# Causal attention: row maxima of two heads in one VectorE instruction over two PSUM banks, diagonal tiles masked by TensorE

### Which function is being tuned?

```python
x = x + layernorm(attn_a(layernorm(x)))        # x: 1 x 2048 x 256
x = x + layernorm(block_b(layernorm(x)))       # attention in segments of 128-wide heads, then 8 experts, top 2

def attn_a(x):                                 # 16 heads of 16
    q, k, v = rotary(x @ w_qkv)
    scores = q @ k.T / sqrt(16)
    scores = where(key <= query, scores, -inf) # causal over T = 2048
    return softmax(scores) @ v @ w_o
```

### What was edited?

A ring step for maxima now fills two neighbouring banks, one for each head of a stack, and one VectorE instruction reduces both. The ring serves these as two slots of two banks; all other users still take one bank. The diagonal of a stack is three steps: the first two query tiles (three blocks of 128 keys), the third (384 keys) and the fourth (512 keys). TensorE adds the mask to the one block of 128 that holds the diagonal, with two bf16 products of 64 rows for each head and query tile, and VectorE runs the plain reduction there too. `mx_a` has five entries a row instead of four and is filled once with the mask value. Whole tiles of a group come ahead of its diagonal and no longer wait for the new chunk's keys. The model that makes the order has the new steps and also counts GpSimd.

```diff
-PIECES = [(n, st, t, c, hh) for n, (i, g) in enumerate(GROUPS) for st in range(2) for t in range(TPC) for c in range(i + 1)
-          for hh in range(2)]
+WHOLE = [(t, c) for c in range(NC) for t in range(TPC)]
+EDGES = ("first_two", "third", "fourth")
+PAIRS = [(n, st, what) for n, (i, g) in enumerate(GROUPS) for st in range(2) for what in WHOLE[:i * TPC] + list(EDGES)]
+ENTRIES = NC + 1
+ENTRY = (0, 2, 1, 1)
 KINDS = (1, 0)
-RING_STEPS = ("piece", "maxima", "outputs", "rows", "rotate", "project")
-
-
-def piece_width(i, t, c):
-    return CH if c < i else (t + 1) * P
+RING_STEPS = ("pair", "maxima", "outputs", "rows", "rotate", "project")
+
+
+def pair_width(what):
+    return {"first_two": 3 * P, "third": 3 * P, "fourth": CH}.get(what, CH)
+
+
+def ring_places(steps):
+
+
+    bank, held, uses, place = 0, [None] * NRB, [0] * NRB, {}
+    for step in steps:
+        if step[0] not in RING_STEPS:
+            continue
+        size = 2 if step[0] == "pair" else 1
+        bank = (bank + bank % size) % NRB
+        before = sorted({held[b] for b in range(bank, bank + size)} - {None})
+        uses[bank] += 1
+        for b in range(bank, bank + size):
+            held[b] = (bank, uses[bank])
+        place[step] = (bank, uses[bank], before)
+        bank = (bank + size) % NRB
+    return place
...
-        mx = sb("mx_a", [P, 2, 4 * GH, NC])
-        masked = sb("masked_a", [P, NRB, CH], BF16)
+        mx = sb("mx_a", [P, 2, 4 * GH, ENTRIES])
...
+        def banks_of(step):
+            return ring[:, place[step][0]:place[step][0] + 2, :]
...
+                nc.gpsimd.memset(mx[:], NEG).then_inc(mx_set, 1)
+                pool.wait_ge(mx_set, 1)
...
-                    wait(pe, free(step), at[step] // NRB)
+                    for bank, uses in place[step][2]:
+                        pe.wait_ge(ring_free[bank], uses)
                     return bank_of(step)
 
-                def hide(block, hh):
+                def hide(block, hh, mask):
 
                     s = slice(hh * HR, (hh + 1) * HR)
                     for part in range(2):
-                        last = nc.tensor.matmul(block, pick[s, part, :], mask_k[s, part, :], start=False, stop=part == 1,
+                        last = nc.tensor.matmul(block, pick[s, part, :], mask[s, part, :], start=False, stop=part == 1,
                                                 skip_group_check=True)
                     return last
...
-                def piece(n, st, t, c, hh):
+                def pair(n, st, what):
 
                     i, g = GROUPS[n]
-                    step = ("piece", n, st, t, c, hh)
-                    if (st, t, c, hh) == (0, 0, 0, 0):
+                    step = ("pair", n, st, what)
+                    if (st, what) == (0, WHOLE[0] if i else EDGES[0]):
+                        pe.wait_ge(q_loaded[n % NQR], 64 * (n // NQR + 1))
+                    if (st, what) == (0, "first_two"):
                         pe.wait_ge(k_loaded[g], 64 * (i + 1))
-                        pe.wait_ge(q_loaded[n % NQR], 64 * (n // NQR + 1))
-                    bank = take(step)
-                    w = piece_width(i, t, c)
-                    wide = max(w, 2 * P)
-                    s = slice(hh * HR, hh * HR + TERMS)
-                    nc.tensor.matmul(bank[:, 0:wide], Q[s, n % NQR, st, t * P:(t + 1) * P], K[s, 2 * g + st, c * CH:c * CH + wide],
-                                     start=True, stop=True, skip_group_check=True).then_inc(filled(step), 1)
+                        if n == 0:
+                            pe.wait_ge(const_loaded, 16 * len(consts))
+                    take(step)
+                    banks = banks_of(step)
+
+                    def products(hh, t, out, c, wide, stop):
+                        s = slice(hh * HR, hh * HR + TERMS)
+                        return nc.tensor.matmul(banks[:, hh, out:out + wide], Q[s, n % NQR, st, t * P:(t + 1) * P],
+                                                K[s, 2 * g + st, c * CH:c * CH + wide], start=True, stop=stop, skip_group_check=True)
+
+                    if what == "first_two":
+                        for t in range(2):
+                            for hh in range(2):
+                                products(hh, t, t * P, i, 2 * P, False)
+                            for hh in range(2):
+                                last = hide(banks[:, hh, 2 * t * P:(2 * t + 1) * P], hh, mask_q)
+                    elif what in ("third", "fourth"):
+                        t = 2 if what == "third" else 3
+                        for hh in range(2):
+                            products(hh, t, 0, i, (t + 1) * P, False)
+                        for hh in range(2):
+                            last = hide(banks[:, hh, t * P:(t + 1) * P], hh, mask_q)
+                    else:
+                        t, c = what
+                        for hh in range(2):
+                            last = products(hh, t, 0, c, CH, True)
+                    last.then_inc(filled(step), 1)
...
-                def piece(n, st, t, c, hh):
-                    step = ("piece", n, st, t, c, hh)
-                    i = GROUPS[n][0]
+                def pair(n, st, what):
+                    step = ("pair", n, st, what)
+                    if (n, st, what) == PAIRS[0]:
+                        dve.wait_ge(mx_set, 1)
                     wait_filled(dve, step)
-                    top = mx[:, n % 2, (hh * 2 + st) * TPC + t, c:c + 1]
-                    w = piece_width(i, t, c)
-                    if c < i:
-                        nc.vector.tensor_reduce(top, bank_of(step)[:, 0:w], axis=AX.X, op=ALU.max).then_inc(free(step), 1)
-                        return
-                    if (n, st, t, hh) == (0, 0, 0, 0):
-                        dve.wait_ge(const_loaded, 16 * len(consts))
-                    nc.vector.tensor_tensor_reduce(masked[:, at[step] % NRB, 0:w], bank_of(step)[:, 0:w], mask_q[:, CH - w:CH], 1.0, NEG, ALU.add, ALU.max,
-                                                   top).then_inc(free(step), 1)
+                    scores = banks_of(step)[:, :, 0:pair_width(what)]
+                    halves = mx[:, n % 2, :, :].rearrange("p (hh r) e -> p hh (r e)", hh=2)
+                    if what == "first_two":
+                        scores = scores.rearrange("p hh (b k) -> p hh b k", k=P)
+                        e = st * TPC * ENTRIES + ENTRIES - 1
+                        top = halves[:, :, e:e + 3]
+                    else:
+                        t, entry = {"third": (2, 0), "fourth": (3, 0)}.get(what) or (what[0], ENTRY[what[0]] + what[1])
+                        e = (st * TPC + t) * ENTRIES + entry
+                        top = halves[:, :, e:e + 1]
+                    nc.vector.tensor_reduce(top, scores, axis=AX.X, op=ALU.max).then_inc(free(step), 1)
 
                 def bound(n):
-                    for b in range(NRB):
-                        last = max(at[s] for s in at if s[0] == "piece" and s[1] == n and at[s] % NRB == b)
-                        dve.wait_ge(ring_free[b], last // NRB + 1)
+                    for b in range(0, NRB, 2):
+                        dve.wait_ge(ring_free[b], max(place[s][1] for s in place if s[0] == "pair" and s[1] == n and place[s][0] == b))
                     if n >= 2:
                         wait_filled(dve, ("maxima", n - 2))
-                    nc.vector.tensor_reduce(nm[:, n % 2, :], mx[:, n % 2, :, 0:GROUPS[n][0] + 1], axis=AX.X, op=ALU.max,
+                    nc.vector.tensor_reduce(nm[:, n % 2, :], mx[:, n % 2, :, :], axis=AX.X, op=ALU.max,
                                             negate=True).then_inc(max_ready, 1)
...
-        masks = [core.keep(name, [P, 2, P], BF16) for name in ("pick", "mask_k")]
-        mask_q_all = core.keep("mask_q", [P, CH], BF16)
+        masks = [core.keep(name, [P, 2, P], BF16) for name in ("pick", "mask_q", "mask_k")]
```

More of the change, by code:

```diff
@@ L190, in __init__ @@
         self.now, self.mode, self.half = 0.0, "F", [0.0, 0.0]
-        self.dve = self.act = 0.0
+        self.dve = self.act = self.pool = 0.0
         self.freed = [0.0] * NRB
-        self.use = 0
+        self.bank = 0
         self.exped, self.valued, self.copied, self.bounded, self.loaded = [], [], {}, {}, {}
@@ L197, in __init__ @@
         self.side, self.side_at, self.chunk = [], 0.0, 0
-        self.piece = self.score = 0
+        self.pair = self.score = 0
         self.keys = {0: 0.0}
@@ L218, in run, with room, take @@
         return start + work
[L220 to L226, removed]
+    def room(self, size):
+        b = (self.bank + self.bank % size) % NRB
+        return max(self.freed[b:b + size])
+    def take(self, size, freed):
+        b = (self.bank + self.bank % size) % NRB
+        self.freed[b:b + size] = [freed] * size
+        self.bank = (b + size) % NRB
     def step(self):
         tries = []
[L230 to L234, removed]
+        if self.pair < len(PAIRS):
+            n, st, what = PAIRS[self.pair]
```

(97 more changed lines are left out.)

2 lines of the change are left out of this document (removed).

### What did one profiled run look like?

The page is one execution under the profiler, slowest core; times in us unless marked ns, Lnnn a source line. Parts: engine busy times, 40 slices in busy tenths (PEclk is TensorE's granted clock), DMA queues, the critical chain, the costliest instruction groups (busy, mean ns, idle before and its releaser), DMA issues. The chain is left out here.

```text
span 1039.8 us, 16704 instructions; the slowest of 8 cores (1028.1 to 1039.8 us)
## 1 busy us (share of the span) xinstructions
PE 893.6 (86%) x6028; PEld 596.8 (57%) x6028; DVE 689.0 (66%) x1746; ACT 562.4 (54%) x1200; POOL 199.0 (19%) x125
## 2 busy tenths in 40 slices
PE   4087789799999999999998377878999999689997
PEld 3045445455454444444333366665777777579997
DVE  3366577788878999999700466676556565376775
ACT  2014426564666776777776234774544443456664
POOL 3415012300200000000000045681100000134442
PEclk9569689889899999999999688998999999899999
DMA  5725311611114000000000313003100000445500
GB/s 148 193 70 120 50 29 49 136 16 18 42 49 76 12 16 17 2 1 3 1 2 1 131 37 121 26 21 148 42 1 1 1 2 1 158 162 213 199 16 11
DMA packets 23746, 60.80 MB, mean 58 GB/s; under 512 B 4976, under 2 KB 6640, under 8 KB 22640
## 3 DMA queue, kind: packets, MB, share of 16 engines
q1 hardware_dynamic: 23664, 59.73, 20.3%
HBM read 50.28 MB, written 8.65 MB: 57 GB/s over the span
## 5 line engine op out<-in xcount | busy, mean ns | idle before, releaser
L729 ACT ACTIVATE p_a<-ps_aa 128x512 f32<-128x512 f32 (+3 forms) x640 | 295.4, 541 | 160.2 <-PE ps_aa L656 89.9
L793 DVE TENSOR_REDUCE mx_a<-ring_aa 128x1 f32<-128x512 f32 x384 | 241.3, 682 | 25.6 <-PE ring_aa L627 24.9
L627 PE MATMUL ring_aa<-K_a,Q_a 48*128 48x512 f32 (+2 forms) x640 | 211.9, 449 | 33.0 <-DMA Q_a<-qk_a 25.9
L656 PE MATMUL ps_aa<-Q_a,K_a 50*128 50x512 f32 (+2 forms) x640 | 219.8, 449 | 21.2 <-DMA Q_a<-nmT_lo_a 17.9
L656 PEld LDWEIGHTS ps_aa<-Q_a,K_a 50*128 50x128 f32 x640 | 102.0, 192 | 116.8 <-ACT p_a L729 80.9
L627 PEld LDWEIGHTS ring_aa<-K_a,Q_a 48*128 48x128 f32 x640 | 106.4, 197 | 86.8 <-issue 51.2
L675 PE MATMUL po_aa<-p_a,spare 128*17 128x512 f32 (+3 forms) x1280 | 150.3, 567 | 0.0
L797 DVE CUSTOM_DVE_ANT_0 masked_a<-ring_aa,mask_q 128x128 bf16<-128x128 f32 (+3 forms) x256 | 114.5, 483 | 39.0 <-PE ring_aa L627 38.5
L1505 PEld LDWEIGHTS b_po<-V_b,b_pT 128*128 128x128 f32 x576 | 73.3, 191 | 34.8 <-issue 33.4
L1470 PE MATMUL b_ps<-K_b,O_then_Q 128*128 128x512 f32 (+1 forms) x160 | 76.4, 563 | 8.1 <-PEq L1083 8.1
L1505 PE MATMUL b_po<-V_b,b_pT 128*128 128x128 f32 x576 | 78.2, 276 | 3.8 <-DVE b_o L1626 3.8
(11 more groups left out here) (212 smaller groups left out, 1596.9 us busy)
## 6 DMA issues: line engine op xcount, KB each, us to landing
e_w<-in_w_experts SPq DMA_DIRECT2D x5, 2688.0 KB, 9.4
spare<-in_w_experts SPq DMA_DIRECT2D x3, 2688.0 KB, 11.1
qk_a<-fr_r_hi SPq DMA_DIRECT2D x16, 256.0 KB, 3.0
qk_a<-fr_r_lo SPq DMA_DIRECT2D x16, 256.0 KB, 3.0
K_a<-qk_a SPq DMA_DIRECT2D x32, 128.0 KB, 6.2
Q_a<-qk_a SPq DMA_DIRECT2D x32, 128.0 KB, 4.4
O_then_Q<-in_x SPq DMA_DIRECT2D x4, 512.0 KB, 11.6
K_a<-qk_a SPq DMA_DIRECT2D x32, 64.0 KB, 5.7
```

What stands on the lines that cost most here:

```text
L627: nc.tensor.matmul(bank[:, 0:wide], Q[s, n % NQR, st, t * P:(t + 1) * P], K[s, 2 * g + st, c * CH:c * CH + wide], start=True, stop=True, s ...
L656: last = nc.tensor.matmul(bank[:, s0:CH], K[s, 2 * g + st, kt * P:(kt + 1) * P], Q[s, n % NQR, st, s0:CH], start=True, stop=not diagonal, ...
L729: nc.scalar.activation(p[:, u % NPU, h, c0:CH], ps[:, b % NSB, c0:CH], ACT.Exp, scale=SCALE_A).then_inc(exped, 1)
L793: nc.vector.tensor_reduce(top, bank_of(step)[:, 0:w], axis=AX.X, op=ALU.max).then_inc(free(step), 1)
```

### How fast was the old version?

| what | us |
|---|---|
| measured, median of 3 (range) | 1045.87 (1042.54 to 1045.99) |
| profiled execution, slowest core, span | 1039.8 |
| the same, all cores | 1028.1 to 1039.8 |
| TensorE (PE) busy | 893.6 |
| VectorE (DVE) busy | 689.0 |
| ScalarE (ACT) busy | 562.4 |
| GpSimd (POOL) busy | 199.0 |
| maxima of whole tiles, line 793, 384 instructions | 241.3 |
| maxima of diagonal tiles, line 797, 256 instructions | 114.5 |
| last use of the ring for maxima | about 512 |
| last product of the first attention | about 569 |

### What was predicted before the run?

VectorE looked like the limit late in the 110 to 569 us stretch, not earlier. 28 us saved, 25 given to the tail, some 10 gained elsewhere, 8 paid back: about 5 us faster, 1041 us, range 1028 to 1055.

### Did it help?

The edit cost 1.4% of the run time.

The changed kernel takes 1059.7 us (median of 4 runs, 1056.2 to 1062.0) against 1045.9 us before: ratio 1.0136, 95% interval 1.0104 to 1.0169. It is 14 us slower.

The account below looks back on a forecast made before the run.

Parts of the forecast that it names:

- VectorE would have 28 us less to do: On VectorE's maxima: 192 pairs of whole tiles save 15 us, diagonal tiles in fewer instructions about 13 us more.
- 0.08: Fixed cost in us of one VectorE maximum, so a pair of whole tiles takes about 1.15 us instead of 1.23.
- the maxima would come earlier by all that VectorE saves, and only lengthen the tail: Maxima done 28 us sooner leave some 42 more exponentials after the last maximum, 25 us; only 2 to 3 us come out.
- the coarser refill of the two slots: In the ring, two slots of two banks refill more coarsely than four banks; a risk given no size.
- starved stretches would shrink and bring some 10 us: Shorter starved stretches, and whole tiles starting before the new keys, may add some 10 us of gain.
- the mask products cost TensorE 19 us, of which 5 to 8 reach the end: 512 more mask products on TensorE, 0.6 us a stack, 19 us in all, 5 to 8 reaching the end.
- The other side, 1056 us: Rival: TensorE is the real limit, its 19 us of masks and VectorE's slot waits reach the end; slower had chance 0.25.

### Why was the prediction wrong?

The main cause of the 14 us: maxima in pairs of banks let TensorE refill the ring only two tiles at a time, its fixed order then leaves VectorE without work between refills, and the later maxima leave ScalarE dry once. With the pairing alone undone and everything else of the change kept, the kernel took 1038.5 us instead of 1059.7; with the pairing alone put into the kernel before, 1062.4 us instead of 1046.4.

The groups of heads are counted from 0 to 15; the maxima of a group close with one small reduction, and its outputs are there when its last value product is done. VectorE's idle time is that from the close of the maxima of group 3 to that of group 15, ScalarE's gap the longest between the outputs of 11 and of 12:

| kernel | time, us | VectorE idle, us | ScalarE's longest gap, us |
|---|---|---|---|
| before | 1045.9 | 54 | 2.5 |
| before, with the pairing alone | 1062.4 | 77 | 7.5 |
| changed | 1059.7 | 84 | 8.6 |
| changed, order kept, banks handed over singly | 1064.4 | 79 | 8.7 |
| changed, with single banks | 1038.5 | 58 | 3.3 |

With the pairing alone the outputs of 11 were 2.6 us sooner than before and those of 12 11.8 us later, so its loss arises there. Against single banks the 21 us of the changed kernel arise otherwise, for the most part ahead of group 11: its outputs of 11 are 24.7 us later than theirs, those of 15 27.1 us. That stretch was not taken apart.

- **That VectorE would have 28 us less to do: mis-sized.** Its busy time fell by 19.3 us (689.0 to 669.7). Back to back, pairs start 1.13 us apart and single tiles 0.598 us, so merging saves 0.066 us, not 0.08. The 0.613 us a tile behind the 0.08 came from six tiles in 3.68 us, and so spread the longer end of the last one (0.68 us) over all six. For 352 instructions fewer 0.066 us makes 23 us; where the other 4 went was not taken apart. The Trainium skill, Vector Engine (DVE) Microarchitecture Reference, section 5.2 "Measured stream behaviour on trn2", puts the built-in operations at 1.0417 ns a column and about 75 ns an instruction. An estimate from these figures is 1.217 us for two tiles of 512 and 1.142 for a pair; the traces have 1.20 and 1.13, which fits the slope as stated with a fixed part of about 65 ns.
- **That the maxima would come earlier by all that VectorE saves, and only lengthen the tail: the step that failed.** The tail is the run of exponentials left when the last maximum is done. The sum took the maxima to be done 28 us sooner and put the coarser refill of the two slots at nothing. They were done 21.3 us later (close of group 15: 511.9 to 533.2 us), since VectorE's idle time between the maxima of group 3 and those of 15 grew from 54.0 to 84.4 us: 30.4 us more idle, 17.4 less busy, and 8.7 that the maxima of group 3 were late already. (These are medians over the cores, so they add up to 21.7.) The tail after them got shorter, from 53.8 to 46.5 us, and gave 7.3 us back; 21.3 less 7.3 is the 14 us.
- **That starved stretches would shrink and bring some 10 us: the wrong sign.** They grew by 30 us, 23 us with the pairing alone. For long stretches of the last four groups VectorE has 0.30 us of nothing in each cycle of 2.65 us, in which TensorE fills both pairs at once and then turns to scores and the value products of a unit (eight in the trace, four in the prediction). The coarser refill, named as a risk with "almost no margin" and no price, was the largest term of all.
- **That the mask products cost TensorE 19 us, of which 5 to 8 reach the end: not borne out.** With them left out of the maxima, and the order kept, the kernel took 1058.1 us, ratio 1.0125 against 1.0136, whose intervals overlap nearly in full. TensorE was busy 902.3 us without them and 905.6 with them, so they added 3.3 us to its busy time. Within its order TensorE waits for ScalarE and for the ring (the weight loads of the scores sat idle 130.9 us without the masks and 118.6 with them), and the masks fit into those waits. Their effect on a newly made order was not tried.
- **The other side, 1056 us: close in time, half right in reason.** It had TensorE as the real limit, with its added masks and VectorE's waits on the two slots reaching the end together. The waits were it; the masks cost nothing that could be seen, and the kernel with single banks, which has the same products on TensorE, took 21 us less, so TensorE's work was not the limit.
- **What nobody had priced: the slack between two queues of work.** The maxima of group 12 used to close 8.7 us ahead of the last outputs of group 11. They came 1.9 us behind, ScalarE idled 8.59 us, and the outputs of 12 lost 9.3 us more than those of 11. A delay that had cost 3.7 us so far cost 13.0 from there on.

Whether both banks are handed over together does not matter: with the pairs' order kept, but each bank of a whole tile waited for, reduced and released by itself, the kernel took 1064.4 us (ratio 1.0164). What of the loss is the order in twos, and what the alignment (a pair starts on an even bank, so 33 times a bank is passed over), was not taken apart. Nor was it tried why the kernel with single banks and masks by TensorE is 0.8% faster than the kernel before; its maxima of group 3 close at 99.8 us instead of 113.5 and those of group 15 at 497.4 instead of 511.9, so nearly all the lead of its maxima is there by group 3.

### What carries over to other kernels?

A merged instruction over two buffers is priced by two numbers: the fixed cost it saves, here 0.066 us a pair, and the coarser refill, here 23 us of added idle time, with the pairing alone, on the engine it was to relieve. Where a producer with a fixed order serves several consumers, look at how much filled work stands ahead of each while it serves the others, and write the producer's order down: a short pattern that repeats, with a small idle time on each consumer, points to the order and not to one of them as the limit. And check the slack between two chained streams at each handover; a delay costs little until the slack is used up: here 3.7 us before, 13.0 behind that point.

### What did the runs show of the hardware?

- Products that TensorE adds can be free while it is "busy" 86% of the span: with 512 mask products of 238 ns in flight (47.3 us together) left out and the order kept, TensorE's busy time fell by 3.3 us and the kernel's time did not change measurably.
- A gap costs twice on TensorE. While ScalarE was dry, TensorE was busy 3.34 of 5 us from 415 to 420 us and 3.37 of 5 from 420 to 425; the granted clock was 1.00 in the first stretch, 0.51 in the second (the lower level, 1.2 GHz) and 0.73 from 425 to 435, and the same eight value products that took 1.05 us elsewhere took 1.76 us at 428.88, where the granted clock was 0.57. The windows of the kernel after:

```profile
415.00:420.00 5.00, 3.34 (x35) 1.66 (x31) 4.87 (x8) 0.87 (x2) 0.00 (x0) 1.00 0.29 79
420.00:425.00 5.00, 3.37 (x12) 1.63 (x11) 4.97 (x7) 0.00 (x0) 0.00 (x0) 0.51 0.01 3
425.00:435.00 10.00, 9.96 (x60) 4.75 (x62) 8.21 (x8) 7.34 (x15) 0.00 (x0) 0.73 0.01 2
```

- With one head a bank, a ring of three banks took 1102.9 us and one of four 1038.5, each with a list of steps made for it: the fourth bank is worth 64 us here.
